# Routed FFN: gate and up weights of all experts held in SBUF, token rows gathered by a table

**Profiler page.** The page is one execution under the profiler, slowest core; times in us unless marked ns, Lnnn a source line. Parts: engine busy times, 40 slices in busy tenths (PEclk is TensorE's granted clock), DMA queues, the critical chain, the costliest instruction groups (busy, mean ns, idle before and its releaser), DMA issues. The chain is left out here.

```text
span 3078.7 us, 46333 instructions
## 1 busy us (share of the span) xinstructions
PE 2662.3 (86%) x14822; PEld 1777.9 (58%) x14822; DVE 1911.4 (62%) x3510; ACT 1511.3 (49%) x2540; POOL 773.1 (25%) x744
## 2 busy tenths in 40 slices
PE   6899988886999999999999967888579998868885
PEld 4444434554888888888888744555344443445553
DVE  5666633435777777777777755666466664346664
ACT  4466651213555555555555424555246666225552
POOL 1200000105344344443444132222120000042221
PEclk9799999897999999999999988999779999889998
DMA  2550000001000000000000039999300000079998
GB/s 74 209 197 0 0 1 16 19 16 45 25 22 22 18 22 24 22 22 18 22 25 18 1 150 308 334 338 320 110 1 1 0 0 1 22 258 328 333 334 266
DMA packets 111657, 303.02 MB, mean 98 GB/s; under 512 B 12352, under 2 KB 13248, under 8 KB 110464
## 3 DMA queue, kind: packets, MB, share of 16 engines
q1 hardware_dynamic: 92832, 258.38, 23.6%
q0 software_dynamic: 18656, 42.48, 6.0%
HBM read 220.89 MB, written 79.92 MB: 98 GB/s over the span
## 5 line engine op out<-in xcount | busy, mean ns | idle before, releaser
L1319 ACT ACTIVATE L1a_ph<-single 128x512 fp32r<-128x512 f32 (+3 forms) x384 | 174.4, 490 | 180.0 <-PE single L1406 179.2
L702 DVE TENSOR_REDUCE L1b_least<-single 128x1 f32<-128x512 f32 (+3 forms) x304 | 191.2, 660 | 106.2 <-PE single L524 74.3
L702 DVE TENSOR_REDUCE L0a_least<-single 128x1 f32<-128x512 f32 (+3 forms) x304 | 191.2, 660 | 106.2 <-PE single L524 74.4
L1460 DVE TENSOR_TENSOR L1a_pl<-single,L1a_ph 128x512 fp32r<-128x512 f32 (+3 forms) x384 | 199.2, 548 | 52.8 <-ACT L1a_ph L1319 52.1
L1476 DVE SCALAR_TENSOR_TENSOR x<-single,L1a_rinv,x 128x512 f32<-128x512 f32 x256 | 189.2, 744 | 58.4 <-PE single L1070 58.4
L1310 ACT ACTIVATE L1a_probs<-pair,L1a_least 128x128 f32<-128x128 f32 (+7 forms) x256 | 190.1, 744 | 71.4 <-DVE L1a_least L1454 70.1
L1454 DVE TENSOR_REDUCE L1a_least<-pair 128x1 f32<-128x128 f32 (+7 forms) x256 | 190.5, 749 | 43.0 <-PE pair L1395 42.4
L1287 POOL TENSOR_TENSOR L1a_swapped<-L1a_swapped,L1a_sin 128x512 f32<-128x512 f32 x80 | 129.2, 1615 | 303.4 <-ACT L1a_swapped L1351 303.4
L413 ACT ACTIVATE L0a_probsT<-pair 128x896 f32<-128x896 f32 (+2 forms) x192 | 151.3, 811 | 67.1 <-PE pair L543 47.6
L413 ACT ACTIVATE L1b_probsT<-pair 128x896 f32<-128x896 f32 (+2 forms) x192 | 151.3, 811 | 65.7 <-PE pair L543 46.2
L1406 PE MATMUL single<-ident,L1a_probs 128*128 128x128 f32 x1152 | 168.9, 274 | 1.4 <-ACT L1a_probs L1310 1.4
(11 more groups left out here) (478 smaller groups left out, 7041.2 us busy)
## 6 DMA issues: line engine op xcount, KB each, us to landing
L1f_raw<-in_L1f_w SPq DMA_DIRECT2D x96, 512.0 KB, 5.6
L1g_raw<-in_L1f_w SPq DMA_DIRECT2D x96, 512.0 KB, 5.9
slots<-L0a_pad_row SPq DMA_DIRECT2D x2, 12784.0 KB, 55.6
L1f_wd<-in_L1f_w SPq DMA_DIRECT2D x48, 512.0 KB, 5.2
L1g_wd<-in_L1f_w SPq DMA_DIRECT2D x48, 512.0 KB, 4.8
L1a_raw<-in_L1a_w SPq DMA_DIRECT2D x80, 256.0 KB, 2.6
L1f_xb<-slots SPq DMA_DIRECT2D x47, 272.0 KB
L1g_xb<-slots SPq DMA_DIRECT2D x47, 272.0 KB
```

Of the source, the lines that this page charges most:

```text
L702: dve.tensor_reduce(a.least[:, part, qt, first:first + heads], g.bank(4 + f % 2)[:, 0:heads * w].rearrange("p (j k) -> p j k", j=heads), A ...
L1319: act.activation(p_tile(ph, u, i), turned_bank(u, i), ACT.Copy).then_inc(p_high, 1)
L1460: dve.tensor_tensor(p_tile(pl, u, i), turned_bank(u, i), p_tile(ph, u, i).bitcast(F32), ALU.subtract)\
```

**Old kernel.**

- time, median of 2 runs: 3084.12 us (3078.51 to 3089.73)
- profiled execution: 3080.4 us, span 3078.7 us
- busy over the span: PE 86%, DVE 62%, ACT 49%, POOL 25%
- DMA: 303.02 MB, mean 98 GB/s
- `L1f_raw<-in_L1f_w`, `L1g_raw<-in_L1f_w`: 96 DMAs of 512.0 KB each, 5.6 and 5.9 us to landing
- `slots<-L0a_pad_row`: 2 DMAs of 12784.0 KB, 55.6 us to landing

**Computes.**

```python
scores = sigmoid(x @ gate_w.T) + bias                  # x [1024, 512], 16 experts
topk_w, topk_idx = top_k(scores, 4)
topk_w = topk_w / (sum(topk_w, -1, keepdims=True) + 1e-20)
cw = sum(one_hot(topk_idx, 16) * topk_w[..., None], axis=1)
g = einsum('th,eih->eti', x, Wg)                       # inner width 256
u = einsum('th,eih->eti', x, Wu)
zw = silu(g) * u * cw.T[:, :, None]
out = einsum('eti,ehi->th', zw, Wd)
out = out + silu(x @ Sg.T) * (x @ Su.T) @ Sd.T         # the shared expert
```

**Patch.** All sixteen experts' gate and up weights get a place of their own in SBUF (`store`, 16 x 4 x 512 floats on each partition), in the room of buffers that are needed only ahead of the loop. Three experts are loaded at the stage's start, two when the loop begins and one in each of the next eleven turns. ScalarE and VectorE read the expert's number from the table themselves and split from `store` at an address known at run time; the split weights lie in a ring of three half sets instead of four, and the second half of a set is split one turn later than the first. The scatter into slots and its padded DRAM lists fall away. The normalised rows are stored once, in token order; a table (token and weight of every slot) is made by 32 small bf16 matmuls from one-hot operands that VectorE writes, and each block's rows are gathered by one indirect DMA of GpSimd. Every expert now has at least one block.

```diff
-        self.slots_dram = [nc.dram_tensor(f"slots{i}", (NB * P, ROW), F32, kind="Internal").ap() for i in range(2)]
+        self.rows_dram = nc.dram_tensor("rows", (T + P, H), F32, kind="Internal").ap()
...
-                    sp.wait_ge(pad_step, 2)
-                    for to in g.slots_dram:
-                        sp.dma_start(to.rearrange("(b p) f -> p b f", p=P),
-                                     pad_row[:, :].unsqueeze(1).to_broadcast([P, NB, ROW])).then_inc(g.padded, 16)
-                    sp.dma_start(g.sum_dram[0][T:T + P, :], pad_row[:, 0:H]).then_inc(g.padded, 16)
+                    sp.wait_ge(pad_step, 1)
+                    for to in (g.rows_dram, g.sum_dram[0]):
+                        sp.dma_start(to[T:T + P, :], pad_row[:, :]).then_inc(g.padded, 16)
...
+def pair_set(b, p):
+
+    return (2 * (b + 1) + p) % PAIRS
...
-        raw = sb("raw", [P, WRING, GU, H])
-        wh, wl = sb("wh", [P, 2, GU, H], F32R), sb("wl", [P, 2, GU, H], F32R)
+        y, xb = rows[:, 0:YRING, :], rows[:, NT - XRING:NT, :]
+        z = rows[:, YRING, :].rearrange("p (n i) -> p n i", n=2)
+        zT = rows[:, YRING + 1, :].rearrange("p (n c t) -> p n c t", n=2, c=IC)
+        wh, wl = sb("wh", [P, PAIRS, 2, H], F32R), sb("wl", [P, PAIRS, 2, H], F32R)
...
+        store = sb("store", [P, NE, GU, H])
...
-                def gate_up_weights(b, e):
-                    q = raw_set(b)
-                    if b >= WRING - 1:
-                        sp.wait_ge(w_split, 2 * (b - WRING + 2))
-                    for p in range(2):
-                        src = d["L1f_w"][:, e, pair(p), :] if b < 0 else d["L1f_w"][:, bass.ds(e, 1), pair(p), :].squeeze(1)
-                        sp.dma_start(raw[:, q, pair(p), :], src).then_inc(raw_loaded[q][p], 16)
+                def stored(e):
+                    sp.dma_start(store[:, e, :, :], d["L1f_w"][:, e, 0:GU, :]).then_inc(store_loaded[e], 16)
...
-                def tokens(b):
-                    if b >= XRING:
-                        sp.wait_ge(summed[b % 2], 16 * ((b - XRING) // 2 + 1))
-                    sp.dma_start(xb[:, b % XRING, :], slots_dram[b * P:(b + 1) * P, :]).then_inc(xb_loaded[b % XRING], 16)
-
-                gate_up_weights(-1, NE)
+                sp.dma_start(shared_raw[:, :, :], d["L1f_w"][:, NE, 0:GU, :]).then_inc(shared_loaded, 16)
                 down_weights(-1, NE)
+                for e in range(EARLY):
+                    stored(e)
+                for t in range(NT):
+                    sp.wait_ge(ln.row_ready, t + 1)
+                    sp.dma_start(g.rows_dram[t * P:(t + 1) * P, :], rows[:, t, :]).then_inc(rows_stored, 16)
                 sp.wait_ge(table_ready, 1)
-                experts = [expert_of(b) for b in range(2)]
-                for b in range(2):
-                    gate_up_weights(b, experts[b])
-                down_weights(0, experts[0])
-                sp.wait_ge(scattered, 16 * NT * TOPK)
-                for b in range(3):
-                    tokens(b)
+                down_weights(0, expert_of(0))
                 for t in range(NT):
                     sp.wait_ge(added, t + 1)
                     sp.dma_start(sums_dram[0][t * P:(t + 1) * P, :], g.x[:, t, :]).then_inc(kept, 16)
                 for b in range(NB):
-                    if b + 2 < NB:
-                        experts.append(expert_of(b + 2))
-                        gate_up_weights(b + 2, experts[b + 2])
-                    if b + 3 < NB:
-                        tokens(b + 3)
+                    if b == 0:
+                        sp.wait_ge(weight_ready, 1)
+                        sp.wait_ge(z_ready, ITEMS)
+                        sp.wait_ge(out_ready, NT)
+                        for e in range(EARLY, EARLY + 2):
+                            stored(e)
+                    if b + EARLY + 2 < NE:
+                        stored(b + EARLY + 2)
                     if b + 1 < NB:
-                        down_weights(b + 1, experts[b + 1])
+                        down_weights(b + 1, expert_of(b + 1))
...
-                pool.wait_ge(slot_ready, 1)
-                pool.wait_ge(ln.row_ready, NT)
-                pool.wait_ge(g.padded, 80)
-                for t in range(NT):
-                    for k in range(TOPK):
-                        pool.indirect_dma_start(out=slots_dram, out_offset=bass.IndirectOffsetOnAxis(ap=slot[:, t, k:k + 1], axis=0),
-                                                in_=rows[:, t, :], in_offset=None).then_inc(scattered, 16)
+                pool.wait_ge(constants, 9)
+
+                def tokens(b):
+                    if b >= XRING:
+                        pool.wait_ge(b_turned, b - XRING + 1)
+                    pool.indirect_dma_start(out=xb[:, b % XRING, :], out_offset=None, in_=g.rows_dram,
+                                            in_offset=bass.IndirectOffsetOnAxis(ap=token[:, b:b + 1], axis=0))\
+                        .then_inc(xb_loaded[b % XRING], 16)
+
+                pool.wait_ge(g.padded, 64)
+                pool.wait_ge(rows_stored, 16 * NT)
+                pool.wait_ge(token_ready, 1)
+                for b in range(AHEAD):
+                    tokens(b)
                 pool.wait_ge(kept, 16 * NT)
                 for b in range(NB):
+                    if b + AHEAD < NB:
+                        tokens(b + AHEAD)
                     pool.wait_ge(y_ready, b + 1)
-                    pool.wait_ge(xb_loaded[b % XRING], 16 * (b // XRING + 1))
                     if b >= 2:
                         pool.wait_ge(summed[b % 2], 16 * (b // 2))
                     pool.indirect_dma_start(
                         out=sums_dram[b % 2],
-                        out_offset=bass.IndirectOffsetOnAxis(ap=xb[:, b % XRING, TOKEN:TOKEN + 1].bitcast(U32), axis=0),
+                        out_offset=bass.IndirectOffsetOnAxis(ap=token[:, b:b + 1], axis=0),
                         in_=y[:, b % YRING, :], in_offset=None, compute_op=ALU.add).then_inc(summed[b % 2], 16)
...
-                def weights_high(b):
-                    q, r = weight_set(b), raw_set(b)
-                    for p in range(2):
-                        act.wait_ge(raw_loaded[r][p], 16 * ((b + 1) // WRING + 1))
-                        if b >= 1:
-                            act.wait_ge(gu_ready, b - 1) if b >= 2 else act.wait_ge(items_ready, ITEMS)
-                        act.activation(wh[:, q, pair(p), :], raw[:, r, pair(p), :], ACT.Copy).then_inc(w_high, 1)
+                def weights_high(b, p, e):
+                    if b < 0:
+                        act.wait_ge(shared_loaded, 16)
+                    elif b < NE:
+                        act.wait_ge(store_loaded[b], 16)
+                    n = 2 * (b + 1) + p
+                    if 3 <= n < 5:
+                        act.wait_ge(items_ready, ITEMS)
+                    elif n >= 5:
+                        act.wait_ge(w_done, n - 4)
+                    src = shared_raw[:, pair(p), :] if b < 0 else store[:, bass.ds(e, 1), pair(p), :].squeeze(1)
+                    act.activation(wh[:, pair_set(b, p), :, :], src, ACT.Copy).then_inc(w_high, 1)
+
+                def expert_of(b):
+                    return act.value_load(block_i[0:1, b:b + 1], min_val=0, max_val=NE - 1)
...
-                weights_high(0)
-                weights_high(1)
+                act.wait_ge(table_ready, 1)
+                experts = [expert_of(b) for b in range(2)]
+                weights_high(0, 0, experts[0])
+                weights_high(0, 1, experts[0])
                 block_high(0)
+                weights_high(1, 0, experts[1])
                 block_high(1)
                 for b in range(NB):
-                    act.wait_ge(gu_ready, b + 1)
+                    if b + 1 < NB:
+                        weights_high(b + 1, 1, experts[b + 1])
+                    act.wait_ge(w_done, 2 * b + 2)
                     act.activation(sg[:, b % 2, :], g.bank(b % 2)[:, 0:INNER], ACT.Silu).then_inc(sg_ready, 1)
                     if b + 2 < NB:
                         block_high(b + 2)
...
                     act.activation(zT[:, b % 2, :, :], g.bank(6 + b % 2)[:, 0:INNER].rearrange("p (c t) -> p c t", c=IC),
                                    ACT.Copy).then_inc(zT_ready, 1)
                     if b + 2 < NB:
-                        weights_high(b + 2)
+                        experts.append(expert_of(b + 2))
+                        weights_high(b + 2, 0, experts[b + 2])
...
+                told_ps = g.bank(7)[:, 0:FACTS * NB]
+                for t in range(NT):
+                    pe.wait_ge(at_offset_ready, t + 1)
+                    pe.wait_ge(fact_ready, t + 1)
+                    for i in range(t * TOPK, (t + 1) * TOPK):
+                        mm = pe.matmul(told_ps, at_offset[:, i, :], fact[:, i, :, :], start=i == 0, stop=i == PICKS - 1)
+                mm.then_inc(told_ready, 1)
...
```

(215 more changed lines are left out.)

24 lines of the change are left out of this document (8 added, 16 removed).

**Forecast.** The prediction took full DMA engines and an in-order chain of splits to bound the block loops. Loops 40 us plus 6 us ahead of them gave 3084 - 46 = 3038 us, range 2990 to 3090 us.

**After the run.** The edit saved 2.8% of the run time.

The kernel after takes 2996.68 us (2996.33 to 2997.02, 2 runs) against 3084.12 us before: a ratio of 0.9722, interval 0.9693 to 0.9752. Its profiled execution took 2997.02 us, span 2995.0 us.

A forecast was written before the change was run, and what follows sets the result against it.

The forecast's parts named there:

- DMA as the limit of the loop, and about 1 MB of 2 MB per block off it once the experts are loaded: Block loops of L1f and L1g: DMA engines full, share 1.02; about 1 MB of 2 MB per block goes after block 10.
- A late block gains 0.5 us, because the chain of splits hides the rest of the wait: L1f and L1g loops, 36 later blocks: 0.5 us each; some 0.85 us of weight wait goes, ScalarE's expert read adds 0.3 us.
- ScalarE's read of the expert: Block loop: reading the expert's number on ScalarE adds to the in-order chain of splits, taken as 0.3 us a block.
- Early blocks gain 0.2 us: L1f and L1g loops: 11 early blocks, while experts are still being loaded, gain 0.2 us each.
- Ahead of the loop 3 us a stage, from two large terms that cancel: Before each loop: 32 scatters go; one-hot operands, table matmuls and a gather replace them; gain 3 us a stage, 6 us in both.
- VectorE's sixteen operands: Ahead of the loop: VectorE builds sixteen one-hot operands before the shared expert's last products, an estimated 13 us.
- The case for the other side: Block loop: costly register reads or queued gathers make a block 6.8 us, time about 3135 us; slower by over 2% had 0.11.
- The padding of 25 MB at the start: Kernel start: this padding lies off the path, so no gain was counted for it.

**Why the prediction was right on the direction and short on the size.**

The forecast was 3038 us, 46 us gained, in a range of 2990 to 3090 us. Measured were 2996.68 us, 87 us gained. The direction held. The outcome held most likely, a change within 2%, did not come: the time fell by 2.8%, which had a chance of 0.32, and it lies near the lower end of the range.

**The main cause of the gain is DMA traffic taken out of the block loop.** Before, each of 47 blocks loaded 1 MB of gate and up weights, and the DMA engines were full (share 1.02 at 334 GB/s). With those loads left out of the old kernel from block 11 on, it took 2993.19 us against 3081.64 us; with 34 copies of 1 MB a stage put back into the new kernel, to a DRAM buffer that nobody reads and no compute engine waits for, it took 3074.99 us.

What these runs show to be full is the time of the 16 DMA engines; that HBM is the limit they do not show. The Trainium skill, "DMA: Bandwidth & Descriptors", section "Specifications", gives about 358 GB/s as one core's limit of HBM, its half of a stack that two cores share. The 330 to 334 GB/s of the full stretches lie 7 to 8% under it, but the trace does not bear it out as what binds here. Profile pages of the new kernel, without and then with the copies:

```profile
...
HBM read 154.33 MB, written 40.37 MB: 65 GB/s over the span
...
```

```profile
...
HBM read 225.64 MB, written 111.67 MB: 110 GB/s over the span
...
```

The 68 copies (71.3 MB) are counted once on the queues, but are both read from HBM and written to it. In late blocks that adds 1.05 MB every 6.47 us to the queues' 331 GB/s, an estimated 490 GB/s of HBM traffic, at nearly the DMA share (1.01, before 1.02) and the rate on the queues (331 GB/s, before 334 GB/s) of the kernel before. Single slices of 1.9 us in the new kernel's first blocks reach 433 GB/s.

**DMA as the limit of the loop, and about 1 MB of 2 MB per block off it once the experts are loaded:** right. The row ring, which the chain of waits named, was not the limit: with eight places instead of six the old kernel took 3083.51 us against 3086.21 us.

**A late block gains 0.5 us, because the chain of splits hides the rest of the wait:** this term was mis-sized, by a factor of two. A late block gained 1.0 us (6.25 to 5.26 us in the first stage, 6.31 to 5.32 us in the second). The chain of splits (high part, two low parts, gate, transposes, and again) exists, but without the waits it runs in 5.15 us, about as long as TensorE's own work on a block. A late block of the last stage after, timeline (start us, us, engine, line, operation):

```profile
...
2887.80 0.41 DVE L2016 TENSOR_TENSOR L1g_xn<-L1g_sg,pair 128x256 f32<-128x256 f32 x1
...
2888.39 0.38 PE L1845 MATMUL single<-ident,L1g_xn 128*128 128x128 f32 x2
...
2888.81 0.38 ACT L1741 ACTIVATE L1g_xn<-single 128x256 f32<-128x256 f32 x1 [1.34 <-PE single L1845]
...
2889.47 2.01 ACT L1704 ACTIVATE L1g_wh<-L1g_store 128x1024 fp32r x2 [0.27 <-issue]
...
2890.67 2.36 DVE L1888 TENSOR_TENSOR L1g_wl<-L1g_store,L1g_wh 128x1024 fp32r<-128x1024 f32 x2 [1.19 <-ACT L1g_wh L1704]
...
2892.95 0.41 DVE L2016 TENSOR_TENSOR L1g_xn<-L1g_sg,pair 128x256 f32<-128x256 f32 x1
...
```

From the gate's product at 2887.80 through transposes, their copy, two high parts and two low parts to the next product at 2892.95 are 5.15 us. The forecast had put 5.7 us there: it returned 0.85 us of ScalarE's 1.45 us of waiting and then added 0.3 us for ScalarE's read of the expert. That read appears as the 0.27 us ahead of the high parts, so its price was about right, but it does not show in the period: the median late block took 5.13 us with it, and 5.15 us in the old kernel with the late loads left out, where ScalarE has no such read. In that old kernel TensorE sets the pace, busy 99.15 of 100 us, and ScalarE waits 9.2 us over 19 blocks, 0.48 us a block, for TensorE's gate and up products, which is room enough for 0.27 us. The number to use was at hand before the change: TensorE busy 85.30 us over sixteen blocks is 5.33 us a block, close to the 5.26 and 5.32 us that came.

**Early blocks gain 0.2 us:** 0.55 and 0.30 us were measured. They stay DMA-bound (share 0.97 at 326 GB/s), as sixteen experts are still being loaded. Single traces do not settle so small a gain: the first eleven blocks took 6.64 and 5.97 us each in the old kernel with eight row buffers, 6.38 and 6.25 us with six.

**Ahead of the loop 3 us a stage, from two large terms that cancel:** that they nearly cancel is right, with 1.3 and 2.7 us gained to block 0's gate; the size is not settled, as the same code took 91.0 and 90.0 us there in the new kernel with the copies put back, against 94.4 us. The last stage after, timeline (first and last one-hot operands, the shared expert's second item, its last products, the first gate and up product):

```profile
...
2658.79 0.69 DVE L1970 TENSOR_TENSOR L1g_shared_raw<-L1g_offset_f,L1g_in_block 128x512 bf16<-128x512 bf16 x1
...
2670.95 1.13 DVE L1972 TENSOR_TENSOR L1g_fact<-L1g_at_block,L1g_facts 128x940 bf16<-128x940 bf16 x1
...
2674.26 0.68 DVE L1901 TENSOR_TENSOR L1g_z_all<-L1g_gate,pair 128x512 f32<-128x512 f32 x1
...
2686.22 13.91 PE L1808 MATMUL single<-L1g_wd,L1g_z_all 128*128 128x512 f32 x32
...
2704.79 0.80 PE L1832 MATMUL pair<-L1g_wh,L1g_bh 128*128 128x512 f32 x1 [2.72 <-DVE L1g_bl L1895]
...
```

VectorE's sixteen operands take from 2658.79 to 2672.08 us, 13.3 us (estimate 13 us), and they stand ahead of the shared expert's second item, which starts 58.3 us into the stage; before the change it was 43.3 us. The scatters' 40 us are gone, so from the shared expert's last products to the loop it is 18.6 us and not 40.5 us. The case for the other side, register reads or gathers that slow a block to 6.8 us, did not come: the slower part of the loop, with DMA nearly full, had 5.95 us a block.

The padding of 25 MB at the start was rightly put off the path: the first attention stage took 480.1 us before and 477.3 us after, and 480.0 us in the new kernel with the copies put back, where those 25 MB are not written either.

**What to carry to other kernels.**

When DMA is full, the chain of waits can name whichever transfer came last: here more buffers for that one moved the wait to the next transfer, from sums to rows, and left the time where it was (0.9983 of it), and fewer bytes gave the gain. To size such a gain, take out the waits and compute each remaining limit by itself, the in-order chain between engines and the busiest engine, and take the longer: here 0.27 us of work added to a chain that had room cost nothing that could be measured. Weights that come back many times, here 47 loads of at most 16 different sets, are worth the room of buffers that are dead by the time the loop starts.

**What was not expected of the hardware.**

In the loop, GpSimd's indirect DMAs took about twice the DMA engines' time per byte that SyncE's plain loads took. The DMA queues (packets, MB, share of 16 engines) in 2850 to 2900 us, the kernel before and then the kernel after:

```profile
...
## 3 DMA queue, kind: packets, MB, share of 16 engines
q1 hardware_dynamic: 4494, 14.41, 77.9%
q0 software_dynamic: 1152, 2.10, 23.8%
...
```

```profile
...
## 3 DMA queue, kind: packets, MB, share of 16 engines
q0 software_dynamic: 2209, 5.16, 58.1%
q1 hardware_dynamic: 1335, 4.82, 30.5%
...
```

Before, SyncE's queue took 0.779 x 50 / 14.41 = 2.7 us of all sixteen engines for 1 MB, and GpSimd's queue (sums by rows of 2 KB) 0.238 x 50 / 2.10 = 5.7 us; after, with gathers on it too, 0.581 x 50 / 5.16 = 5.6 us. So the DMA engines are still 0.87 busy in late blocks at 196 GB/s.

These prices are not constants. The same rows in 2850 to 2950 us, the old kernel with the late loads left out, which has no gathers, and then the new kernel with the copies put back:

```profile
...
q1 hardware_dynamic: 5505, 15.32, 50.5%
q0 software_dynamic: 2761, 5.03, 36.0%
...
```

```profile
...
q1 hardware_dynamic: 4537, 24.68, 67.3%
q0 software_dynamic: 3542, 8.30, 33.3%
...
```

For 1 MB that is 3.3 us on SyncE's queue and 7.2 us on GpSimd's, then 2.7 and 4.0 us. The first of these kernels also shows a share of 0.87, at 204 GB/s, where the prices of the full loop before would make it 0.70. So the share alone does not say how near the limit is. Why a byte costs more on GpSimd's queue is not settled by these runs. Packet size is one candidate: in the loop before, SyncE's packets held 3.2 KB and took 0.139 us of one engine, GpSimd's 1.8 KB and 0.165 us, much closer by the packet than by the byte.
